# Attention block on one core: the second transpose of each period placed between the two score tiles

**Profiler page.** How to read it: one execution, slowest core, us unless ns; L and a number is a source line. 1 busy time by engine, 2 the same in 40 slices (tenths; PEclk the granted TensorE clock), 3 DMA queues, 4 the chain that set the end, 5 groups by cost and what they waited for, 6 DMA issues and landing times.

```text
span 3387.5 us, 126067 instructions
## 1 busy us (share of the span) xinstructions
PE 3335.5 (98%) x54876; PEld 2612.0 (77%) x54876; DVE 2994.7 (88%) x4693; ACT 2730.9 (81%) x4997; POOL 960.4 (28%) x921
## 2 busy tenths in 40 slices
PE   6989999999999999999999999999999999999998
PEld 4777777777777777777777777777777777777776
DVE  8989989898898988989889898898989989898886
ACT  6777878888888788887888888888888878888875
POOL 2222322323232232322323223232232322323222
PEclk9999999999999999999999999999999999999999
DMA  3112221222212222222222212222122221222112
GB/s 122 40 55 78 63 87 50 70 83 69 81 53 69 75 71 87 64 61 64 80 83 61 71 55 86 76 62 81 51 77 80 63 88 50 70 80 69 47 43 85
DMA packets 218789, 237.27 MB, mean 70 GB/s; under 512 B 27776, under 2 KB 153728, under 8 KB 218240
## 3 DMA queue, kind: packets, MB, share of 16 engines
q1 hardware_dynamic: 218240, 229.22, 22.8%
HBM read 136.33 MB, written 34.08 MB: 50 GB/s over the span
## 4 chain that ended last, share of the span: by engine, by line
PE 90%; DVE 7%; ACT 1%; issue 0%; DMA 0%; POOL 0%; DVEq 0%; POOLq 0%; ACTq 0%
PE turned L379 37%; PE turned L490 19%; PE scores L478 18%; PE turned L501 16%; DVE pT L796 3%; DVE neg_max L787 3%; ACT probs L653 1%; ACT pT L665 1%; DVE dev L767 1%; PE scores L379 0%; DVE k_nat L842 0%; DVE att L809 0%; DVE q_nat L842 0%; DVE w_qkv L879 0%; DVE stats L751 0%
## 5 line engine op out<-in xcount | busy, mean ns | idle before, releaser
L796 DVE TENSOR_TENSOR pT<-turned,pT 128x512 f16<-128x512 f32 x2048 | 1314.4, 683 | 358.5 <-ACT pT L665 354.5
L665 ACT ACTIVATE pT<-turned 128x512 f16<-128x512 f32 x2048 | 1111.4, 595 | 398.0 <-PE turned L501 379.7
L653 ACT ACTIVATE probs<-scores,neg_max 128x1024 f32<-128x1024 f32 x1024 | 1140.4, 1114 | 128.1 <-DVE neg_max L787 128.1
L787 DVE TENSOR_REDUCE neg_max<-scores 128x1 f32<-128x1024 f32 x1024 | 1201.2, 1215 | 0.0
L501 PEld LDWEIGHTS turned<-ident,probs 64*128 64x128 f32 x16384 | 635.1, 139 | 227.0 <-ACT probs L653 64.0
L478 PE MATMUL scores<-k_nat,q_nat 64*128 64x512 f16 x3072 | 752.8, 378 | 2.1 <-DMA k_swap<-k_nat 1.2
L478 PE MATMUL scores<-k_swap,q_swap 64*128 64x512 f16 x3072 | 748.2, 379 | 0.0
L501 PE MATMUL turned<-ident,probs 64*128 64x64 f32 x16384 | 706.0, 226 | 27.3 <-ACT probs L653 23.7
L379 PE MATMUL turned<-xn,w_qkv 128*64 128x256 f16 (+1 forms) x9144 | 721.5, 310 | 5.5 <-DVE w_qkv L879 5.1
L490 PE MATMUL turned<-pT,v_sb 128*64 128x256 f16 x12288 | 720.0, 274 | 0.1
L490 PEld LDWEIGHTS turned<-pT,v_sb 128*64 128x64 f16 x12288 | 651.6, 110 | 18.0 <-DVE pT L796 0.2
(11 more groups left out here) (75 smaller groups left out, 1752.6 us busy)
## 6 DMA issues: line engine op xcount, KB each, us to landing
x_in<-x SPq DMA_DIRECT2D x240, 256.0 KB, 3.2
q_swap<-q_nat SPq DMA_DIRECT2D x256, 128.0 KB, 2.4
recip_rows<-recip_dram SPq DMA_DIRECT2D x256, 128.0 KB, 3.0
resid<-x SPq DMA_DIRECT2D x128, 256.0 KB, 3.0
out<-out_sb SPq DMA_DIRECT2D x120, 256.0 KB, 2.0
k_swap<-k_nat SPq DMA_DIRECT2D x128, 128.0 KB, 2.4
recip_dram<-recip_turned SPq DMA_DIRECT2D x512, 1.0 KB
att<-att_spare SPq DMA_DIRECT2D x32, 256.0 KB, 2.6
```

Of the source, the lines that this page charges most:

```text
L653: nc.scalar.activation(probs[:, t % 2, :], scores[:, t % 2, :], ACT.Exp, bias=neg_max[:, t % 4:t % 4 + 1], accum_out=row_sum[:, t // 8 % 2 ...
L665: nc.scalar.activation(pT[:, half % 2, 0, :, tile, q0:q0 + HD], turned_bank(J, tile, bank).rearrange("p (s q) -> p s q", q=HD), ACT.Copy). ...
L787: nc.vector.tensor_reduce(neg_max[:, t % 4:t % 4 + 1], scores[:, t % 2, :], AX.X, ALU.max, negate=True).then_inc(max_ready, 1)
L796: nc.vector.tensor_tensor(part[1], turned_bank(J, tile, bank).rearrange("p (s q) -> p s q", q=HD), part[0], ALU.subtract).then_inc(pT_lo, 1)
```

**Old kernel.**

- time, median of 3 runs: 3388.26 us (3387.61 to 3389.83)
- time of the profiled execution: 3389.24 us
- its span: 3387.5 us
- TensorE (PE), busy: 3335.5 us, 98%
- VectorE (DVE), busy: 2994.7 us, 88%
- ScalarE (ACT), busy: 2730.9 us, 81%
- TensorE, share of the chain that ended last: 90%
- VectorE, share of that chain: 7%
- mean granted TensorE clock, share of full: 0.997

**Computes.**

```python
xg = xf.reshape(b, NUM_GROUPS, c // NUM_GROUPS, s).astype(jnp.float32)
mean = xg.mean(axis=(2, 3), keepdims=True)
var = xg.var(axis=(2, 3), keepdims=True)
xn = ((xg - mean) * jax.lax.rsqrt(var + EPS)).reshape(b, c, s)
xn = (xn * norm_g[None, :, None] + norm_b[None, :, None]).astype(x.dtype)
qkv = jnp.einsum('oc,bcs->bos', qkv_w, xn) + qkv_b[None, :, None]
q, k, v = jnp.split(qkv, 3, axis=1)          # each to (b, 8, 64, 1024)
scale = 1.0 / math.sqrt(math.sqrt(hd))
w = jnp.einsum('bhct,bhcs->bhts', q * scale, k * scale)
w = jax.nn.softmax(w.astype(jnp.float32), axis=-1).astype(qkv.dtype)
a = jnp.einsum('bhts,bhcs->bhct', w, v).reshape(b, c, s)
h = jnp.einsum('oc,bcs->bos', proj_w, a) + proj_b[None, :, None]
return (xf + h).reshape(b, c, *spatial)
```

**Modification.** In each period the second turn, with the waits for its banks, is issued between the two scores. The order turn, score, score, turn becomes turn, score, turn, score; the wait for the second tile's exponentials stands before the second turn, as it stood before the second score. No other engine's program is changed.

```diff
                     score_tile(c)
                 pe.wait_ge(probs_ready, 2 * J + 2)
-                if scored:
-                    score_tile(c + 1)
 
 
                 if J == 0:
...
                 if J >= 7 and J % 2:
                     pe.wait_ge(att_scaled, (J - 7) // 2 + 1)
                 turn_tile(J, 1)
+
+                if scored:
+                    score_tile(c + 1)
 
 
                 pe.wait_ge(pT_lo, 4 * J + 1)
```

**Outcome.** Run time went up by 0.52%.

The kernel takes 3406.43 us (3405.61 to 3407.36) where it took 3389.05 us, a ratio of 1.0052 with a 95% interval of 1.004 to 1.0064: 17.4 us slower.

The account below looks back on a forecast made before the run. TensorE, busy 98% of the span, was taken to bound the kernel. The terms summed as 3388 + 26 + 10 = 3424 us, shaded to 3418, with a range of 3384 to 3442 us.

Parts of the forecast that it names:

- the joints: Steps between TensorE's matmul groups: the new order adds 0.05 us per period, about +26 us in 511 periods.
- The wait: Second turn waits for the scaled attention, second score behind it: about 0.65 us in one period per image, +10 us.
- "tenths": Waits of the second turn in other odd periods: may add tenths of a us, not in the sum.
- charged +0.09 us: On TensorE, a score-to-score step becomes a score-to-product step, costing 0.09 us more per period.
- credited 0.04 us: On TensorE, a turn-to-product step becomes a turn-to-score step, saving 0.04 us per period.
- rival for a faster kernel: Score-to-product step on TensorE has no hole; 511 x 0.04 us saved outweighs the waits: 3378 us; chance of faster 0.10.
- What gave nothing, as predicted: ScalarE gets the second turn sooner, but its exponentials wait for VectorE's maxima: no gain at the end.

**Why the prediction had the direction, and its main term was wrong.**

An image is worked through in 32 periods. In each, TensorE makes two turns (transposes of the exponentials) and two scores, and then dense or value products. The change moved each period's second turn ahead of the second score, and the kernel became 17.4 us slower, 3406.43 us against 3389.05. The prediction said 3418 us in a range of 3384 to 3442, from two terms: +26 us for the joints, the steps from one group of matmuls to the next, and +10 us for a wait. The wait was right in kind and too small. The joints, the larger term, cost nothing. So part of the nearness is luck: a charge for joints that cost nothing made up for waits that the sum left out.

**The main cause: an earlier wait in three periods of each image.** The second turn writes banks that hold the last value product until VectorE has scaled it. In periods 9, 17 and 21 the scaling stands in VectorE's queue behind reciprocals and behind statistics or a normalisation of the next image, and ends too late for a turn that comes half a score phase (0.65 us) earlier. The second score, which needs none of this, stands behind the turn in TensorE's queue and waits as well: in a period 21 the turn starts at 1854.28 in place of 1853.44, and the score at 1854.80. Beside a kernel before of 3388.32 us, the new order in those three periods alone took 3406.02 us; the new order in all periods but those three, 3388.88 us; the new order everywhere with the scaling put ahead of that VectorE work, 3386.26 us. So the place of the scaling explains the whole loss.

**The wait was priced from one period in 32, and three were hit.** The prediction gave period 21 its full 0.65 us in each of 16 images, +10 us. It cost 0.65 us, in the 14 middle images, 9.1 us. For other odd periods the prediction named "tenths", but left them out of its sum. Periods 9 and 17 cost 0.29 and 0.27 us, in 14 and 15 images, so the waits came to about 17.2 us. Period 21 lost the whole step because the turn was at that wait already. In the kernel before, the period took 6.70 us, 0.24 more than its like. In the old order with the early scaling it took 6.46 us and the kernel 3384.96 us, 3.4 us less than the kernel before: that hidden loss given back.

**The joints were to cost 26 us, and cost nothing.** The prediction charged +0.09 us for a score followed by a product, which the trace confirms, and credited 0.04 us for a turn followed by a score in place of a product. The credit was the step that failed: it is 0.09 us, as large as the charge. The 0.04 us came from whole lengths of turns: 0.55 us for the first one up to a score, 0.59 us for the second up to the product. But the first turn, behind a dense product, starts slower than the second, behind a score. Like with like is the start of the last matmul of a group against the start of the first of the next. The `x2` of a turn is here the last pair of its 16 matmuls. In the timeline of the kernel before:

```profile
1706.08 0.23 PE L501 MATMUL turned<-ident,probs 64*128 64x64 f32 x2
1706.14 0.38 PE L478 MATMUL scores<-k_nat,q_nat 64*128 64x512 f16 x1
...
1707.87 0.23 PE L501 MATMUL turned<-ident,probs 64*128 64x64 f32 x2
1708.03 0.30 PE L490 MATMUL turned<-pT,v_sb 128*64 128x256 f16 x2
```

and of the kernel after:

```profile
1717.03 0.23 PE L501 MATMUL turned<-ident,probs 64*128 64x64 f32 x2
1717.09 0.38 PE L478 MATMUL scores<-k_swap,q_swap 64*128 64x512 f16 x1
...
1717.53 0.38 PE L478 MATMUL scores<-k_nat,q_nat 64*128 64x512 f16 x1
1717.84 0.30 PE L490 MATMUL turned<-pT,v_sb 128*64 128x256 f16 x2
```

In the kernel before, the first turn took 0.49 us from its start to its last pair (1705.59 to 1706.08), the second 0.43 (1707.44 to 1707.87): the 0.06 us that hid in the comparison. From a turn's last matmul to a score pass 0.06 us, to a product 0.15 (medians over the periods of the trace before 0.061 and 0.153); from a score's last to the next pair 0.21, to a product 0.31 (0.212 before and 0.306 after). A product behind either costs 0.09 us more than work of the same shape, so the hole was there before the change, behind the turn, and stands behind the score after it. Credit and charge cancel: with 463 of 511 periods in the new order the kernel took 3388.88 us, against 3388.32. The prediction's rival for a faster kernel, at 3378 us, fell with the same step: it took away the hole ahead of the product, which is there, and kept the credit of 0.04 us.

The rows suggest a reason: turns and scores use tiles of 64 rows by 128 columns (`64*128`), products tiles of 128 by 64 (`128*64`). The Trainium skill says in TensorEngine Tiling (Array Packing), Key Properties, that changing the tiling mode drains TensorE, while moving to another tile of the same mode does not. By that rule the number of changes per period decides, and both orders have two. This case's traces agree: 0.09 us at the change, whichever group stands ahead of it, and no hole from score to turn (0.212 us, the pace of the scores themselves). No run changed the tile shape alone, so the shape as the reason is read from these rows and not shown by an experiment.

**What the profile's list of waits shows and what it doesn't.** Of the kernel after, who waited for the scaling:

```profile
L810 DVE TENSOR_TENSOR att<-turned,recip_rows x256: 395/410/426, 88.0 to 3395.7; 128x256 f32<-128x256 f32 x128
...
who waited for it (us, times):
  PE turned L501: 10.3, 15
```

Those 15 are the waits of period 21 alone. The 29 waits of periods 9 and 17 are not in the list: the score ahead is recorded up to its modelled end, which leaves only 0.06 to 0.08 us of idle TensorE before the turn. They show in the weight loads, here in period 9:

```profile
1773.64 0.71 PE L501 MATMUL turned<-ident,probs 64*128 64x64 f32 x16
...
1774.52 0.41 DVE L810 TENSOR_TENSOR att<-turned,recip_rows 128x256 f32<-128x256 f32 x1
...
1775.04 0.60 PEld L501 LDWEIGHTS turned<-ident,probs 64*128 64x128 f32 x16 [0.54 <-issue]
1775.07 0.71 PE L501 MATMUL turned<-ident,probs 64*128 64x64 f32 x16
```

The scaling ends at 1774.93 and the turn starts at 1775.07, 1.43 us behind the first turn of its period (1773.64) in place of 1.19. The weight loads sat idle for 0.54 us before it, where 0.12 us is usual in periods without a wait.

**What gave nothing, as predicted.** ScalarE had the second turned tile sooner, and its idle time only moved from ahead of those copies (398.0 to 140.7 us) to ahead of the exponentials (128.1 to 398.7 us), which wait for VectorE. That the second score now comes later cost VectorE next to nothing: its maxima waited for scores for 0.8 us in the whole run.

**What to carry to other kernels.**

Before moving a group of matmuls forward in a queue that runs in order, look up the slack of every wait that moves with it, in every kind of period and not only in a typical one: a few periods with extra work on another engine can decide the time. Where such a wait is the price, moving the producer earlier in its own queue can remove it, as it did here, and may return a loss that the old order had too. Price a joint from the last start of one group to the first start of the next, for the same pair of neighbours, and count the changes of tile shape instead of charging one side of a swap.

**What was not expected of the hardware.**

Where tiles of 64 by 128 give way to tiles of 128 by 64, TensorE lost about 0.09 us, behind short 64-column transposes (0.153 against 0.061 us) as behind 512-column matmuls (0.306 against 0.212 us). It lost as much on the way back: 0.203 us from a product's last matmul to a turn, where 0.106 us is the pace of the 256-column pairs.

Behind such a change the first pair was slow as well: 0.133 us to the second pair of a 256-column product, against its pace of 0.106, and 0.112 us to the second pair of a turn, against 0.056 where the turn follows a score (medians). From these figures the two changes of a period cost about 0.27 us, an estimate, in either order.
